# Moving the weight-split subtractions of a streamed mixture of experts from VectorE to GpSimd

## The chip, the cores and the metric

The kernel runs on one core of a Trainium2 chip. The metric is the device time of one execution in microseconds (us), lower is better. The core has TensorE (PE, its weight loads are shown as PEld), VectorE (DVE), ScalarE (ACT), GpSimd (POOL) and SyncE (SP, which here only issues DMAs). Each works through its own list of instructions in the order written, and they wait for each other through semaphores.

## The reference, cut to what matters

The program is a chain of two convolution-like attentions, a plain attention, a one-expert-per-token feed-forward layer, another attention and a last feed-forward layer with eight routed experts, four per token, and one shared expert. The change lies in the last layer:

```python
def _L3_ffn_ref(x, Wg, routing_bias, W1, W2, W3, Ws1, Ws2, Ws3):
    E, K = (8, 4); B, S, D = (4, 256, 256); H = D * 2 * 4 // 3      # H = 682
    gate = jnp.einsum('bsd,ed->bse', x, Wg) + routing_bias
    _, top_idx = jax.lax.top_k(gate, K)
    ...                                                              # softmax over the four picked
    out = _swiglu(x, Ws1, Ws2, Ws3)                                  # the shared expert
    h1 = jnp.einsum('bsd,ehd->ebsh', x, W1)
    h2 = jnp.einsum('bsd,ehd->ebsh', x, W2)
    eo = jnp.einsum('ebsh,edh->ebsd', jax.nn.sigmoid(h1) * h1 * h2, W3)
    return out + jnp.einsum('ebsd,bse->bsd', eo, weights)
```

There are 2048 tokens of 256 features. A float32 product is made of three products of a "high" and a "low" half: `high = round(v)`, `low = v - high`, and high·high + high·low + low·high. So every weight tile has to be split before TensorE may use it, and this split is what the change moves.

## The kernel before, in words

The last stage is `streamed` (L1551), about the last quarter of the program. Tokens have been sorted by expert into 39 packs of 256 rows, each pack with one expert. For pack `i` the stage loads the expert's weights (up weights `up_raw`, 128 x 2560, and down weights `down_raw`, 128 x 1280; two slots each, used in turn), splits them, and computes the hidden layer in `n_h` = 5 steps `m` of 128 hidden units. The step counter over all packs is `c = 5 i + m`.

The order on each engine is written out by hand:

- TensorE, per step: `make_hidden(i, m)` (12 matmuls of 256 columns, recorded at L89, into the PSUM bank of parity `c % 2`), in step 1 also four transposes of the next pack's tokens (L1659), then `use_hidden` of two steps back (6 matmuls, L1683). `make_hidden` waits at L1669 for the low half of its own up-weight tile, and at L1666 for the `hidden` product of two steps back, which frees its bank.
- ScalarE, per step: the silu of this step's hidden bank (L1734), the high half of this step's down tile (L1721), and the high half of the *next* pack's up tile `m` (`high_up(i + 1, m)`, L1713). In step 2 the high half of the next tokens (L1705) comes first.
- VectorE, per step: `hidden` = up half times silu (L1771, one input in PSUM, one in SBUF), its high half by a cast (L1775), its low half (L1777, both inputs in SBUF), the low half of the down tile (L1748, both inputs in SBUF), and the low half of the *next* pack's up tile `m` (`low_up(i + 1, m)`, L1753, both inputs in SBUF). In step 2 also the copy of the previous pack's result out of PSUM (`take_out`, L1760) and the low half of the next tokens (`low_x`, L1743, one input in PSUM).
- GpSimd: two casts of row numbers in step 1 (`take_ids`, L1800) and two scattering DMAs of the previous pack's result in steps 3 and 4 (`scatter`, L1806).
- SyncE: the weight loads, two packs ahead, each after the split that used its slot last is done.

One up tile `m` is not a contiguous piece of the 2560 columns: `up()` (L1586) addresses four pieces of 128 columns, at `m*128`, `640 + m*128`, `1280 + m*128` and `1920 + m*128`. `tile_of` (L1593) picks just these four pieces.

Of the kernel before, what the change touches and what calls it, by code (L numbers as in the profile page):

```python
# [18 lines left out]
ALU = mybir.AluOpType  # L19
ACT = mybir.ActivationFunctionType  # L20
# [7 lines left out]
KD = D // P  # L28
# [1522 lines left out]
def streamed(nc, G, name, w, n_h, packs, scr_x, scr_y, out):  # L1551
# [13 lines left out]
    with Phase(nc, name) as ph:  # L1565
# [24 lines left out]
        def down(r, a, m):  # L1590
            return SD[:, r, a, m * D:(m + 1) * D]

        def tile_of(weights, m):  # L1593
            return weights.rearrange("p (w m n) -> p w m n", w=2 * KD, m=n_h)[:, :, m, :]

        def turned():
            return ps[:, 2, :].rearrange("p (k t) -> p k t", k=KD)

# [3 lines left out]
        with nc.Block() as block:  # L1602
# [48 lines left out]
            @block.tensor  # L1651
            def _(pe):
                def turn_x(i):
                    pe.wait_ge(x_loaded[i % RINGX], 16 * (i // RINGX + 1))
                    if i:
                        pe.wait_ge(S["x_lo"], i)
                    for j in range(HALVES):
                        for k in range(KD):
                            last = pe.transpose(turned()[:, k, j * P:(j + 1) * P],  # L1659
                                                XT[:, i % RINGX, j, k * P:(k + 1) * P], ident[:])  # L1660
                    last.then_inc(S["x_turned"], 1)

                def make_hidden(i, m):
                    c = i * n_h + m
                    if c >= 2:
                        pe.wait_ge(S["hidden"], c - 1)  # L1666
                    if m == 0:
                        pe.wait_ge(S["x_lo"], i + 1)
                    pe.wait_ge(S["up_lo"], c + 1)  # L1669
                    for which in range(2):  # L1670
                        last = split_matmuls(pe, ps[:, c % 2, which * PACK4:(which + 1) * PACK4],
                                             lambda a, k: up(i % 2, a, k, m, which), lambda a, k: XS[:, i % 2, a, k, :], KD)
                    last.then_inc(S["up_done"], 1)

                def use_hidden(i, m):
                    c = i * n_h + m
                    pe.wait_ge(S["g_lo"], c + 1)
                    pe.wait_ge(S["down_lo"], c + 1)
                    if m == 0 and i >= 2:
                        pe.wait_ge(S["y_ready"], i - 1)  # L1680
                    for t in range(HALVES):
                        for n, (a, b) in enumerate(((0, 0), (0, 1), (1, 0))):
                            last = pe.matmul(out_bank(i, t), GS[:, a, c % 2, t * P:(t + 1) * P], down(i % 2, b, m),  # L1683
                                             start=m == 0 and n == 0, stop=m == n_h - 1 and n == 2)
                    last.then_inc(S["used"], 1)

                turn_x(0)
                for i in range(packs):
                    for m in range(n_h):
                        make_hidden(i, m)  # L1690
                        if m == 1 and i + 1 < packs:
                            turn_x(i + 1)
                        c = i * n_h + m - LAG
                        if c >= 0:
                            use_hidden(*divmod(c, n_h))
                for c in range(packs * n_h - LAG, packs * n_h):
                    use_hidden(*divmod(c, n_h))

            @block.scalar
            def _(act):  # L1700
# [4 lines left out]
                    act.activation(XS[:, i % 2, 0], turned(), ACT.Copy).then_inc(S["x_hi"], 1)  # L1705

                def high_up(i, m):
                    r = i % 2
                    if m == 0:
                        act.wait_ge(up_loaded[r], 16 * (i // 2 + 1))  # L1710
                        if i >= 2:
                            act.wait_ge(S["up_done"], (i - 1) * n_h)
                    act.activation(tile_of(SU[:, r, 0], m), tile_of(RU[:, r], m), ACT.Copy).then_inc(S["up_hi"], 1)  # L1713

                def high_down(i, m):
                    r, q = i % 2, slice(m * D, (m + 1) * D)
# [23 lines left out]
            def _(dve):  # L1740
# [6 lines left out]
                    dve.wait_ge(S["down_hi"], i * n_h + m + 1)  # L1747
                    dve.tensor_tensor(SD[:, r, 1, q], RD[:, r, q], SD[:, r, 0, q], ALU.subtract).then_inc(S["down_lo"], 1)  # L1748

                def low_up(i, m):  # L1750
                    r = i % 2
                    dve.wait_ge(S["up_hi"], i * n_h + m + 1)
                    dve.tensor_tensor(tile_of(SU[:, r, 1], m), tile_of(RU[:, r], m), tile_of(SU[:, r, 0], m), ALU.subtract).then_inc(S["up_lo"], 1)  # L1753

                def take_out(i):
                    dve.wait_ge(S["used"], (i + 1) * n_h)
                    if i >= 2:
# [1 line left out]
                    banks = ps[:, 4 + 2 * (i % 2):6 + 2 * (i % 2), 0:D]  # L1759
                    dve.tensor_copy(Y[:, i % 2], banks).then_inc(S["y_ready"], 1)  # L1760

                for m in range(n_h):
                    low_up(0, m)
                low_x(0)
                for i in range(packs):
                    for m in range(n_h):
# [9 lines left out]
                        dve.wait_ge(S["g_hi"], c + 1)  # L1776
                        dve.tensor_tensor(GS[:, 1, c % 2], GF[:, c % 2], GS[:, 0, c % 2], ALU.subtract).then_inc(S["g_lo"], 1)  # L1777
                        low_down(i, m)
                        if i + 1 < packs:
                            low_up(i + 1, m)  # L1780
                        if m == LAG and i:
                            take_out(i - 1)
                        if m == 2 and i + 1 < packs:
# [10 lines left out]

            @block.gpsimd
            def _(pool):
                def take_ids(i):
                    pool.wait_ge(x_loaded[i % RINGX], 16 * (i // RINGX + 1))
                    for j in range(HALVES):
# [2 lines left out]
                def scatter(i, j):  # L1802
# [3 lines left out]
                    pool.indirect_dma_start(scr_y, row, Y[:, i % 2, j, :], None, bounds_check=TOP * TOKENS - 1,  # L1806
                                            oob_is_err=False).then_inc(y_stored[i % 2], 16)

                take_ids(0)
                take_ids(1)  # L1810
                for i in range(packs):
                    for m in range(n_h):
                        if i and m >= n_h - HALVES:
                            scatter(i - 1, m - n_h + HALVES)
                        if m == 1 and i + 2 < packs:
# [474 lines left out]
```

## Time and profile before

| | |
|---|---|
| three executions | 2091.34, 2096.44, 2101.1 us; median 2096.44 us |
| profiled execution | 2091.34 us, its span 2089.4 us |
| busy over the whole span | PE 1575.2 us, DVE 1385.4 us, ACT 704.8 us, POOL 547.7 us |
| mean granted TensorE clock | 0.872 of full speed |

The span is the time from the first to the last instruction in the trace. Busy shares over the whole span mix stages with different limits; the `streamed` stage has to be read by itself. The page's costliest group in it is the 2340 matmuls of `make_hidden` (315.5 us busy, a figure in which pipelined matmuls overlap), and VectorE's 195 `low_up` subtractions take 132.9 us.

### The profile page before, as it was taken

Reading aid. Unit: us, or ns where it says so; the run is one execution under the profiler, and the core shown is the slowest. Engines: PE = TensorE matmul, PEld = TensorE weight load, DVE = VectorE, ACT = ScalarE, POOL = GpSimd, SP = SyncE. Lnnn points to the kernel's source line nnn. Section 1 sums busy time; section 2 is a strip of 40 time slices with the busy share of each in tenths; the row PEclk is TensorE's granted clock in tenths of the full one; section 3 lists DMA queues with packets and bytes.
Section 4 is the critical chain, followed back from the end, with each engine's and each line's share of the span. In section 5 each row is a group of like instructions: output and inputs, shape, how many; then the busy total and the mean of one; then the engine's idle time right before and its main releaser. Section 6 shows DMA issues by size and latency. Waiting matters only on the chain. (4 is left out here: it accounts for less than half of the span.)

```text
span 2089.4 us, 38903 instructions
## 1 busy us (share of the span) xinstructions
PE 1575.2 (75%) x13182; PEld 1219.6 (58%) x13182; DVE 1385.4 (66%) x2823; ACT 704.8 (34%) x1457; POOL 547.7 (26%) x761
## 2 busy tenths in 40 slices
PE   4957568479988477853294899649978999999991
PEld 3536454447765245531163456428868999999990
DVE  4846466656646655653124688565648999999996
ACT  2311012225543143431032256522105555555550
POOL 1521203440002601020331340017861222222210
PEclk8979789769998688985597989969989999999995
DMA  3464634353304533238122543104126566565545
GB/s 108 152 172 136 170 100 128 116 150 111 115 1 133 142 74 71 60 108 277 64 63 75 152 121 101 39 2 149 62 89 223 195 217 205 197 212 211 197 147 201
DMA packets 286764, 274.01 MB, mean 131 GB/s; under 512 B 59033, under 2 KB 263676, under 8 KB 280958
## 3 DMA queue, kind: packets, MB, share of 16 engines
q1 hardware_dynamic: 274647, 249.09, 38.7%
q0 software_dynamic: 8688, 21.16, 2.9%
q10 hardware_dynamic: 3264, 1.57, 0.4%
q8 instruction: 102, 1.67, 0.3%
q14 instruction: 63, 0.52, 0.1%
HBM read 194.74 MB, written 79.35 MB: 131 GB/s over the span
## 5 line engine op out<-in xcount | busy, mean ns | idle before, releaser
L787 DVE TENSOR_REDUCE a_maxima<-psum 128x2 f32<-128x512 f32 x384 | 257.3, 687 | 157.1 <-PE psum L578 89.6
L89 PE MATMUL psum<-e_x_split,e_up_split 128*128 128x256 f32 x2340 | 315.5, 284 | 32.4 <-DVE e_hidden L1771 24.4
L89 PEld LDWEIGHTS psum<-e_x_split,e_up_split 128*128 128x128 f32 x2340 | 292.2, 189 | 40.5 <-DVE e_hidden L1771 31.9
L758 ACT ACTIVATE a_probs<-psum 128x512 f32<-128x512 f32 x384 | 224.8, 598 | 262.3 <-PE psum L600 168.3
L1806 POOL DMA_INDIRECT scr_y<-e_y_pack,e_row_of_slot x78 | 93.8, 1202 | 362.0 <-DVE e_y_pack L1760 350.1
L1683 PE MATMUL psum<-e_down_split,e_hidden_split 128*128 128x256 f32 x1170 | 173.7, 284 | 0.8 <-DVE e_down_split L1748 0.8
L578 PE MATMUL psum<-s_k_stack,s_q_stack 96*128 96x256 bf16 x512 | 123.2, 295 | 41.7 <-DMA a_rel_stack<-scr_r 29.3
L1683 PEld LDWEIGHTS psum<-e_down_split,e_hidden_split 128*128 128x128 f32 x1170 | 152.3, 188 | 1.4 <-DVE e_hidden_split L1777 0.8
L1734 ACT ACTIVATE e_silu<-psum 128x256 f32<-128x256 f32 x195 | 75.1, 385 | 218.1 <-PE psum L89 218.1
L1753 DVE TENSOR_TENSOR e_up_split<-e_up_raw,e_up_split 128x512 fp32r<-128x512 f32 x195 | 132.9, 683 | 14.2 <-ACT e_up_split L1713 14.2
L1039 DVE TENSOR_TENSOR a_products<-psum,mask 128x512 f32<-128x512 f32 x128 | 82.9, 685 | 77.5 <-PE psum L972 77.3
L1713 ACT ACTIVATE e_up_split<-e_up_raw 128x512 fp32r<-128x512 f32 x195 | 121.0, 622 | 20.9 <-DMA e_up_raw<-in_w_ffn 20.8
L96 PE MATMUL psum<-RT,p_w_raw 128*128 128x512 f32 x256 | 116.6, 610 | 13.5 <-PEq L65 13.5
L600 PE MATMUL psum<-s_q_stack,s_k_stack 98*128 98x256 bf16 x512 | 113.7, 276 | 3.2 <-DMA s_q_stack<-a_max_rows 2.4
L89 PE MATMUL psum<-x_split,w_split 128*128 128x512 f32 x384 | 95.2, 399 | 4.7 <-DVEq L1471 4.7
L578 PEld LDWEIGHTS psum<-s_k_stack,s_q_stack 96*128 96x128 bf16 x512 | 46.0, 101 | 89.2 <-DVE a_maxima L787 30.1
L96 PE MATMUL psum<-a_wo_raw,a_context_t 128*128 128x256 f32 x320 | 89.8, 416 | 5.5 <-ACT a_context_t L743 4.3
L96 PEld LDWEIGHTS psum<-RT,p_w_raw 128*128 128x128 f32 x256 | 49.8, 196 | 70.8 <-issue 70.1
L412 POOL TENSOR_TENSOR p_rest<-QF,p_parts 128x512 f32<-128x512 f32 x32 | 38.9, 1220 | 191.3 <-DVE p_parts L391 191.3
L972 PE MATMUL psum<-a_q_stack,a_k_stack 96*128 96x128 bf16 x512 | 46.1, 247 | 56.3 <-DMA a_wo_raw<-in_L_conv_w_out 31.1
L1777 DVE TENSOR_TENSOR e_hidden_split<-e_hidden,e_hidden_split 128x256 fp32r<-128x256 f32 x195 | 83.3, 427 | 6.7
L1771 DVE TENSOR_TENSOR e_hidden<-psum,e_silu 128x256 f32<-128x256 f32 x195 | 80.9, 415 | 3.4 <-ACT e_silu L1734 3.4
(246 smaller groups left out, 3142.7 us busy)
## 6 DMA issues: line engine op xcount, KB each, us to landing
e_up_raw<-in_w_ffn SPq DMA_DIRECT2D x39, 1280.0 KB, 7.7
e_down_raw<-in_w_ffn SPq DMA_DIRECT2D x39, 640.0 KB, 4.1
scr_q<-p_parts SPq DMA_DIRECT2D x40, 384.0 KB, 2.7
scr_k<-p_parts SPq DMA_DIRECT2D x40, 384.0 KB, 2.8
a_q_stack<-scr_q SPq DMA_DIRECT2D x96, 128.0 KB, 2.9
s_q_stack<-scr_q SPq DMA_DIRECT2D x96, 128.0 KB, 2.7
s_k_stack<-scr_k SPq DMA_DIRECT2D x96, 128.0 KB, 2.8
a_k_stack<-scr_k SPq DMA_DIRECT2D x84, 128.0 KB, 3.0
```

Of the source, the lines that this page charges most:

```text
L89: last = eng.matmul(out, lhs(a, k), rhs(b, k), start=i == 0, stop=i == len(terms) - 1)
L96: last = eng.matmul(out, lhs(k), rhs(k), start=k == 0, stop=k == n_k - 1)
L578: last = pe.matmul(s_bank(u)[:, t, :], cols(QS, STACK, slot, u, t, P), cols(KS, STACK, slot, u, 0, SEQ), start=True, stop=not rel)
L600: last = pe.matmul(st_bank(u)[:, t, :], cols(KS, K, slot, u, t, P), cols(QS, K, slot, u, 0, SEQ), start=True, stop=not rel)
L758: act.activation(PB[:, u % PR], st_bank(u), ACT.Exp, scale=0.25).then_inc(S["probs"], 1)
L787: dve.tensor_reduce(MX[:, u // 8, :, u % 8], s_bank(u), AX.X, ALU.max).then_inc(S["s_used"], 1)
L1039: dve.tensor_tensor(PB[:, 2 * p:2 * p + 2], st_bank(p), masks[:].unsqueeze(1).to_broadcast([P, 2, 2, P]), ALU.mult).then_inc(S["masked"], 1)
L1683: last = pe.matmul(out_bank(i, t), GS[:, a, c % 2, t * P:(t + 1) * P], down(i % 2, b, m), start=m == 0 and n == 0, stop=m == n_h - 1 and n ...
L1713: act.activation(tile_of(SU[:, r, 0], m), tile_of(RU[:, r], m), ACT.Copy).then_inc(S["up_hi"], 1)
L1753: dve.tensor_tensor(tile_of(SU[:, r, 1], m), tile_of(RU[:, r], m), tile_of(SU[:, r, 0], m), ALU.subtract).then_inc(S["up_lo"], 1)
L1777: dve.tensor_tensor(GS[:, 1, c % 2], GF[:, c % 2], GS[:, 0, c % 2], ALU.subtract).then_inc(S["g_lo"], 1)
L1806: pool.indirect_dma_start(scr_y, row, Y[:, i % 2, j, :], None, bounds_check=TOP * TOKENS - 1, oob_is_err=False).then_inc(y_stored[i % 2], 16)
```

## The change

The 195 `low_up` subtractions (5 for each of 39 packs) move from VectorE to GpSimd, where `low_up(i + 1, m)` stands at the head of each step. Both the high and the low half of the up weights are now made of contiguous 512-column pieces, `m*512` to `(m+1)*512`, instead of the four 128-column pieces of tile `m`. The five pieces together cover the same 2560 columns, but one piece is no longer one tile, so `make_hidden` now waits at each step until all five pieces of its pack are split.

```diff
-        def tile_of(weights, m):
-            return weights.rearrange("p (w m n) -> p w m n", w=2 * KD, m=n_h)[:, :, m, :]
...
@@ TensorE, make_hidden
-                    pe.wait_ge(S["up_lo"], c + 1)
+                    pe.wait_ge(S["up_lo"], (i + 1) * n_h)
...
@@ ScalarE, high_up
-                    r = i % 2
+                    r, q = i % 2, slice(m * UP, (m + 1) * UP)
...
-                    act.activation(tile_of(SU[:, r, 0], m), tile_of(RU[:, r], m), ACT.Copy).then_inc(S["up_hi"], 1)
+                    act.activation(SU[:, r, 0, q], RU[:, r, q], ACT.Copy).then_inc(S["up_hi"], 1)
...
@@ VectorE
-                def low_up(i, m):
-                    r = i % 2
-                    dve.wait_ge(S["up_hi"], i * n_h + m + 1)
-                    dve.tensor_tensor(tile_of(SU[:, r, 1], m), tile_of(RU[:, r], m), tile_of(SU[:, r, 0], m), ALU.subtract).then_inc(S["up_lo"], 1)
...
-                for m in range(n_h):
-                    low_up(0, m)
...
-                        if i + 1 < packs:
-                            low_up(i + 1, m)
...
@@ GpSimd
+                def low_up(i, m):
+                    r, q = i % 2, slice(m * UP, (m + 1) * UP)
+                    pool.wait_ge(S["up_hi"], i * n_h + m + 1)
+                    pool.tensor_tensor(SU[:, r, 1, q], RU[:, r, q], SU[:, r, 0, q], ALU.subtract).then_inc(S["up_lo"], 1)
...
+                for m in range(n_h):
+                    low_up(0, m)
                 take_ids(0)
                 take_ids(1)
                 for i in range(packs):
                     for m in range(n_h):
+                        if i + 1 < packs:
+                            low_up(i + 1, m)
                         if i and m >= n_h - HALVES:
                             scatter(i - 1, m - n_h + HALVES)
```

On VectorE, before, step 2 of a pack in the middle of the stage, with `e_up_split` the split up weights, `e_down_split` the split down weights, `e_hidden` the hidden product, `e_y_pack` the result of the pack before and `e_x_split` the next tokens:

```order
L1771 TENSOR_TENSOR e_hidden<-psum,e_silu 128x256
L1775 CAST e_hidden_split<-e_hidden 128x256
L1777 TENSOR_TENSOR e_hidden_split<-e_hidden,e_hidden_split 128x256
L1748 TENSOR_TENSOR e_down_split<-e_down_raw,e_down_split 128x256
L1753 TENSOR_TENSOR e_up_split<-e_up_raw,e_up_split 128x4x128
L1760 COPY e_y_pack<-psum 128x512
L1743 TENSOR_TENSOR e_x_split<-psum,e_x_split 128x512
```

and in the changed kernel, where the lines are numbered three to ten lower:

```order
L1761 TENSOR_TENSOR e_hidden<-psum,e_silu 128x256
L1765 CAST e_hidden_split<-e_hidden 128x256
L1767 TENSOR_TENSOR e_hidden_split<-e_hidden,e_hidden_split 128x256
L1745 TENSOR_TENSOR e_down_split<-e_down_raw,e_down_split 128x256
L1752 COPY e_y_pack<-psum 128x512
L1740 TENSOR_TENSOR e_x_split<-psum,e_x_split 128x512
```

The fifth instruction is gone from VectorE, here and in the other four steps; the others stand as they did.

On GpSimd, before, one pack in the middle of the stage:

```order
L1800 CAST e_row_of_slot<-e_x_pack 128x1 x2
L1806 DMA scr_y<-e_y_pack,e_row_of_slot 8192x256 x2
```

and in the changed kernel, for the third pack (the first row holds steps 0 and 1, the third row steps 2 and 3; the split of step 4 stands between the two scatters):

```order
L1788 TENSOR_TENSOR e_up_split<-e_up_raw,e_up_split 128x512 x2
L1793 CAST e_row_of_slot<-e_x_pack 128x1 x2
L1788 TENSOR_TENSOR e_up_split<-e_up_raw,e_up_split 128x512 x2
L1799 DMA scr_y<-e_y_pack,e_row_of_slot 8192x256
L1788 TENSOR_TENSOR e_up_split<-e_up_raw,e_up_split 128x512
L1799 DMA scr_y<-e_y_pack,e_row_of_slot 8192x256
```

GpSimd gets five subtractions of 128 x 512 a pack, the last of them behind the first scatter.

## Rows read from the trace of the kernel before

**Rows 1.** Busy time by stretch: us, busy us of each engine, clock, DMA share, GB/s.
```profile
250.00:300.00 50.00, 38.75 (x560) 31.21 (x560) 29.35 (x46) 4.22 (x11) 5.39 (x28) 0.86 0.45 123
...
1663.00:1711.00 48.00, 45.29 (x376) 44.46 (x375) 45.26 (x108) 26.17 (x64) 11.82 (x16) 1.00 0.60 208
```

**Rows 2.** Timeline, one pack of the stage: start, us, engine, line, operation.
```profile
1702.81 1.69 PE L89 MATMUL psum<-e_x_split,e_up_split 128*128 128x256 f32 x12 [0.69 <-DVE e_hidden L1771]
...
1704.34 0.87 PE L1683 MATMUL psum<-e_down_split,e_hidden_split 128*128 128x256 f32 x6
...
1708.96 0.42 DVE L1771 TENSOR_TENSOR e_hidden<-psum,e_silu 128x256 f32<-128x256 f32 x1
...
1709.48 0.29 DVE L1775 CAST e_hidden_split<-e_hidden 128x256 fp32r<-128x256 f32 x1
...
1709.81 0.43 DVE L1777 TENSOR_TENSOR e_hidden_split<-e_hidden,e_hidden_split 128x256 fp32r<-128x256 f32 x1
...
1710.15 0.42 DVE L1748 TENSOR_TENSOR e_down_split<-e_down_raw,e_down_split 128x256 fp32r<-128x256 f32 x1
1710.49 0.69 DVE L1753 TENSOR_TENSOR e_up_split<-e_up_raw,e_up_split 128x512 fp32r<-128x512 f32 x1
...
1711.09 0.42 DVE L1771 TENSOR_TENSOR e_hidden<-psum,e_silu 128x256 f32<-128x256 f32 x1
...
1714.88 1.69 PE L89 MATMUL psum<-e_x_split,e_up_split 128*128 128x256 f32 x12 [0.68 <-DVE e_hidden L1771]
```

**Rows 3.** Chain that ended last, where TensorE set the pace: start, us, what.
```profile
1571.54 2.94 PE psum L89 x12
...
1861.53 0.71 PE psum L1683 x6
1862.24 1.43 PE psum L89 x12
1864.10 0.70 PE psum L1683 x6
...
2029.30 1.69 PE psum L89 x12
```

**Rows 4.** Timeline, from one `make_hidden` to the high half on ScalarE.
```profile
1709.77 1.59 PE L89 MATMUL psum<-e_x_split,e_up_split 128*128 128x256 f32 x12
...
1711.39 0.39 ACT L1734 ACTIVATE e_silu<-psum 128x256 f32<-128x256 f32 x1 [0.93 <-PE psum L89]
...
1711.98 0.62 ACT L1713 ACTIVATE e_up_split<-e_up_raw 128x512 fp32r<-128x512 f32 x1
```

**Rows 5.** GpSimd's subtraction in the stage ahead: count, duration ns min/median/max.
```profile
L1535 POOL TENSOR_TENSOR h_hidden_split<-h_hidden,h_hidden_split x32: 1276/1307/1335, 1417.1 to 1549.4; 128x512 fp32r<-128x512 f32 x32
```

**Rows 6.** Timeline, GpSimd beside VectorE, stage ahead.
```profile
1481.11 1.00 POOL L1527 DMA_INDIRECT scr_x<-x_rows,slots  x1 [0.17 <-issue]
...
1483.38 1.33 POOL L1535 TENSOR_TENSOR h_hidden_split<-h_hidden,h_hidden_split 128x512 fp32r<-128x512 f32 x1
1483.56 1.45 DVE L1499 CAST h_hidden_split<-h_hidden 128x512 fp32r<-128x512 f32 x1
...
1486.94 0.69 DVE L1495 TENSOR_TENSOR h_hidden<-psum,h_silu 128x512 f32<-128x512 f32 x1 [0.36 <-ACT h_silu L1454]
1487.17 1.32 POOL L1535 TENSOR_TENSOR h_hidden_split<-h_hidden,h_hidden_split 128x512 fp32r<-128x512 f32 x1
```

**Rows 7.** Timeline, GpSimd beside VectorE, an earlier projection.
```profile
1156.33 1.16 POOL L412 TENSOR_TENSOR p_rest<-KF,p_parts 128x512 f32<-128x512 f32 x1 [0.56 <-DVE p_parts L391]
1157.54 0.43 DVE L391 CAST p_parts<-KF 128x512 bf16<-128x512 f32 x1 [1.29 <-ACT KF L364]
1157.88 0.42 DVE L396 CAST p_parts<-p_rest 128x512 bf16<-128x512 f32 x1
1158.04 1.27 POOL L412 TENSOR_TENSOR p_rest<-KF,p_parts 128x512 f32<-128x512 f32 x1 [0.56 <-DVE p_parts L391]
1158.33 1.53 DVE L398 TENSOR_TENSOR p_parts<-p_rest,p_parts 128x512 bf16<-128x512 f32 x1
...
1160.23 0.69 DVE L398 TENSOR_TENSOR p_parts<-p_rest,p_parts 128x512 bf16<-128x512 f32 x1
```

**Rows 8.** Timeline, start of the stage.
```profile
1567.78 3.10 DVE L1753 TENSOR_TENSOR e_up_split<-e_up_raw,e_up_split 128x512 fp32r<-128x512 f32 x5 [14.16 <-ACT e_up_split L1713]
...
1571.54 4.75 PE L89 MATMUL psum<-e_x_split,e_up_split 128*128 128x256 f32 x24 [7.94 <-DVE e_x_split L1743]
```

## Prediction

> **What bounds the kernel now.** The change touches only the last stage, so I read that stage alone. First the busy time by stretch: in 48 us of its middle VectorE is busy 45.26 us and TensorE 45.29 us, GpSimd 11.82 us, at full clock [rows 1]. Two engines look full, so busy time does not say which one leads. The timeline does. From one `hidden` product to the next VectorE takes 1711.09 - 1708.96 = 2.13 us, and its five instructions in between follow each other without a hole: hidden to cast 0.52 (the cast waits for its input), then 0.33, 0.34, 0.34, and 0.60 for `low_up` [rows 2]. TensorE starts a pack at 1702.81 and the next at 1714.88, a period of 12.07 us, and both times it sat idle just before, 0.69 and 0.68 us, for VectorE's `hidden` [rows 2]. VectorE's own sum gives that period: 5 x 2.13 + 2 x 0.6 for the two 512-column instructions of step 2 (0.6 is what `low_up`, of the same width, takes) = 11.85, and some 0.2 of small delays. TensorE, where it leads, needs 1.43 for `make_hidden` and 0.71 for `use_hidden`, and 1.86 from the former's start to the next `use_hidden` where the transposes stand between, so 0.43 for those [rows 3]: 5 x 2.14 + 0.43 = 11.13 us a pack. So VectorE leads, with TensorE 0.9 us a pack behind it. Over the stage the mean period is (2029.30 - 1571.54) / 38 = 12.05 us [rows 3, 8].
>
> **What is removed.** `low_up` leaves VectorE: 0.60 x 5 = 3.0 us a pack, so its own work falls to 11.85 - 3.0 = 8.85 us. Alone that would let TensorE lead and gain 12.05 - 11.13 = 0.92 us a pack, 35 us over 38 packs. That is the ceiling of any gain.
>
> **What is added, 1: a handover with nothing beside it.** Before, the first step of a pack needed only up tile 0, split four steps earlier. Now it needs all five pieces, the last of which is made in step 4 of the pack before. I count from the start of `make_hidden(i, 4)`. Silu starts 1711.39 - 1709.77 = 1.62 later, and ScalarE reaches the end of `high_up` at 1712.60, 2.83 after that start [rows 4]: its list puts the up half last in the step, so it can't come earlier. GpSimd hears of it 0.07 later (a cast ends at 1157.97, GpSimd's subtraction starts at 1158.04) [rows 7]. Its subtraction of this very shape takes 1.31 [rows 5], and TensorE takes another 0.05. So `make_hidden(i + 1, 0)` starts 2.83 + 0.07 + 1.31 + 0.05 = 4.26 us after `make_hidden(i, 4)`, where TensorE has only 2.14 us of work: a hole of 2.1 us in each of 38 packs. From `make_hidden(i, 0)` to `make_hidden(i, 4)` TensorE needs 4 x 2.14 + 0.43 = 8.99, plus 0.10, since the first group after a hole takes 1704.34 - 1702.81 = 1.53 instead of 1.43 [rows 2, 3]. Period: 8.99 + 0.10 + 4.26 = 13.35 us. This is a floor, 1.30 above today's period.
>
> **What is added, 2: the queue on GpSimd.** The fourth subtraction of a pack can start 2.90 after `make_hidden(i, 3)`, which is 0.76 after `make_hidden(i, 4)`; it ends at 2.07. Behind it stands a scatter, 0.17 of issue and 1.00 of work [rows 6], to 3.24, while the fifth subtraction was ready at 2.90: 0.34 us late. `take_ids` in step 1 and the second scatter in step 4 come where nothing waits closely for GpSimd: 0. GpSimd is busy 11.82 us in 48 now [rows 1], 3.0 a pack; with 5 x 1.31 that makes 9.5 us a pack, so by itself it is not a bound.
>
> **What is added, 3: GpSimd and VectorE in each other's way.** No row of this stage shows a GpSimd subtraction beside these VectorE instructions, but earlier stages do. A VectorE subtraction with two inputs in SBUF takes 0.69 alone and 1.53 when GpSimd's subtraction (1158.04 to 1159.31) is under way; it ends 0.55 after that. A cast from SBUF to SBUF beside one takes 1.45 and ends 0.30 after it [rows 6, 7]. The `hidden` product, with one input in PSUM, takes its usual 0.69 across the start of a GpSimd subtraction [rows 6]. And GpSimd's own 1.27 beside a cast that had begun before it, against 1.16 for the one ahead of it, says that the wait goes both ways. So in each step the cast, the `e_hidden` low half and the down low half (1.0 us together) take turns with 1.31 us of GpSimd; `hidden` and the two instructions of step 2 do not.
> The Trainium skill says the same in other words, "SBUF — State Buffer", section "Who interferes with whom": a VectorE instruction in a two-port mode, or with two inputs in SBUF against a GpSimd instruction that reads SBUF, shares one port pair with it, and whoever starts second is blocked until the first is done. By this rule the move buys little: time taken from VectorE comes back as time in which VectorE stands. Without it the sum would stop at the two terms above, 13.7 us a pack; the rows of the earlier stages bear it out.
> I lay one pack out from its start at 0. VectorE is free until 1.96 (silu of step 0 over), does hidden, cast and low half to 3.2; GpSimd, ready at 2.9, then runs to 4.5; the down half waits and ends at 4.9. `hidden` of step 1 is 0.75 late, that of step 2 too. In step 2 copy and `low_x` come on top, so `hidden` of step 3 is done near 11.6 instead of 9.2. TensorE has slack for this: it wants the `hidden` of step 1 at 6.9, of step 2 at 9.0, and that of step 3 only at the next pack's start, after 13. So no stall in the middle of the pack. What stays are the turns near its end: the fourth subtraction waits about 0.3 for a low half under way and the fifth up to 0.3 more, and both are in the handover chain; the first is partly swallowed by the queue of part 2. Bounds: 0 (they never meet) to 0.8 (each waits for two instructions of 0.4). I take 0.4, since in the layout both meet one.
>
> **What is added, 4: the first pack.** VectorE now does its five low halves in 3.10 us right behind ScalarE [rows 8]; GpSimd needs 5 x 1.31 = 6.55, so the last comes 3.4 us later, of which `low_x` (0.6, now on the free VectorE) hides 0.6: +2.8 us, once.
>
> **What changes at no cost.** ScalarE's halves are 512 columns as before, in one piece instead of four. I take 0.62 for both; ScalarE is busy 26.17 of 48 us [rows 1], so only the last one of a pack, inside the chain, could move anything. SyncE's weight loads wait for the same count of low halves and are issued two packs ahead. The last pack has no `low_up` and runs as before.
>
> **The sum.** Period 13.35 + 0.34 + 0.40 = 14.1 us against 12.05. 38 x 2.05 = 78, + 2.8 = 81 us. The profiled execution took 2091.34 us; with 81 it is 2172. The median of the three executions shown is 5.1 us above it, and against that I state the forecast: 2177 us.
>
> **Rivals.**
> *The handover alone* (14%). The engines hardly meet, and the period stays at 13.35 to 13.7: 38 x 1.3 to 1.65 + 2.8 = 52 to 65 us, 2149 to 2162. For it: GpSimd starts many subtractions while VectorE is in `hidden`. Against it: the rows with 1.45 and 1.53.
> *VectorE and GpSimd become one queue* (13%). If nothing of GpSimd's 6.55 us fell beside `hidden`, `low_x` or idle time, a pack would take 8.85 + 6.55 + 0.2 = 15.6 us; half way there is 14.9. 38 x 2.8 to 3.6 + 2.8 = 110 to 138 us, 2206 to 2234. It decides once `hidden` comes over 1.9 us late in mid-pack, for then TensorE stalls there too. For it: the layout has VectorE already 2.4 us late in step 3.
> *TensorE's clock drops* (9%). The new hole is 2.1 to 2.9 us in each 14. In a stretch where TensorE was busy 38.75 of 50 us the granted clock was 0.86, a mixture of full (2.4 GHz) and half (1.2 GHz) [rows 1]. Cold, at the start of this stage, the first group of 12 matmuls took 2.94 us against 1.43 [rows 3]. If one group and a half a pack ran so, 38 x 1.7 = 65 us more: 2242. Against it: a `make_hidden` stream is much denser than that stretch's small matmuls.
> *Faster* (3%). The fifth split comes before TensorE asks, so that the hole is empty, and VectorE's 3.0 us are gained: the period falls to TensorE's 11.13, - 35 + 2.8, 2064 us. It decides if the chain of 4.26 us were under 2.14. Each of its parts but 0.12 us is a row, and ScalarE can't run ahead, as its silu of the step stands first: hence 3%.
>
> **How the numbers follow.** Forecast 60%, at 2177, its own range 2164 to 2200. With the rivals above, 14 + 13 + 9 + 3% and 1% for anything near no change. The range 2149 to 2226 leaves out the clock case, the upper end of the one-queue case and the gain. A measurement of this kernel tells about 0.5% (10 us) from no change: faster 3%, within 1%, slower 96%.
>
> **What would show it.** In the profile of the changed kernel TensorE's idle time before `make_hidden` has GpSimd's `e_up_split` as releaser, 38 times, 2 to 3 us each, and starts of packs stand 14.1 us apart; GpSimd's subtractions read about 1.3 us each; VectorE's cast or low halves read up to 1.5 us where they took 0.29 to 0.43; the chain that ended last runs PE, ACT, POOL at the end of each pack. Clock 1.00 in mid-stage. I am wrong if that idle time is named by VectorE's `hidden` (one queue), if it is under 1.5 us, or if the clock there is below 1.00.

## The result: 110 us slower

The changed kernel takes 2205.24 us (2202.09 to 2207.64, 4 runs) against 2095.24 us for the kernel before (2091.34 to 2101.1, 4 runs on the same chip): a ratio of 1.0522, 95% interval 1.0493 to 1.0551. The forecast was 2177 us, + 81; the time lies in its range, and it was missed by 28 us.

From the page of the changed kernel, the costliest groups of the stage (busy us, mean ns of one, idle before and its releaser):

```profile
span 2203.4 us, 38903 instructions
...
L89 PE MATMUL psum<-e_x_split,e_up_split 128*128 128x256 f32 x2340 | 342.5, 300 | 103.7 <-POOL e_up_split L1788 103.7
...
L1788 POOL TENSOR_TENSOR e_up_split<-e_up_raw,e_up_split 128x512 fp32r<-128x512 f32 x195 | 261.0, 1339 | 214.7 <-ACT e_up_split L1710 213.7
...
L1767 DVE TENSOR_TENSOR e_hidden_split<-e_hidden,e_hidden_split 128x256 fp32r<-128x256 f32 x195 | 138.8, 712 | 6.7
...
L1765 DVE CAST e_hidden_split<-e_hidden 128x256 fp32r<-128x256 f32 x195 | 111.6, 572 | 28.0 <-PE psum L1680 10.4
...
L1745 DVE TENSOR_TENSOR e_down_split<-e_down_raw,e_down_split 128x256 fp32r<-128x256 f32 x195 | 128.3, 658 | 0.0
```

The waits that were announced are there. TensorE now waits for GpSimd's `e_up_split`, 103.7 us in 39 waits; the first, at the stage's start, is 10.31 us, so 2.46 us is left for each of the 38 others. In the kernel before, the same three VectorE groups read:

```profile
L1777 DVE TENSOR_TENSOR e_hidden_split<-e_hidden,e_hidden_split 128x256 fp32r<-128x256 f32 x195 | 83.3, 427 | 6.7
L1748 DVE TENSOR_TENSOR e_down_split<-e_down_raw,e_down_split 128x256 fp32r<-128x256 f32 x195 | 81.4, 417 | 0.0
L1775 DVE CAST e_hidden_split<-e_hidden 128x256 fp32r<-128x256 f32 x195 | 66.1, 339 | 20.6 <-DVE e_hidden L1771 0.5 <-PE psum L1683 0.5
```

VectorE lost its 132.9 us of `low_up`, but its cast and its two low halves grew from 66.1 + 83.3 + 81.4 = 230.8 us to 111.6 + 138.8 + 128.3 = 378.7 us: 148 us came back as time in which they stand.

One handover in the timeline of the changed kernel (start, us, engine, operation, idle before), from the last `make_hidden` of a pack to the first of the next, which answers to [rows 2] and [rows 4]:

```profile
1811.57 1.59 PE L89 MATMUL psum<-e_x_split,e_up_split 128*128 128x256 f32 x12
...
1812.35 1.29 POOL L1788 TENSOR_TENSOR e_up_split<-e_up_raw,e_up_split 128x512 fp32r<-128x512 f32 x1 [0.85 <-ACT e_up_split L1710]
...
1813.20 0.39 ACT L1731 ACTIVATE e_silu<-psum 128x256 f32<-128x256 f32 x1 [0.93 <-PE psum L89]
...
1813.79 0.62 ACT L1710 ACTIVATE e_up_split<-e_up_raw 128x512 fp32r<-128x512 f32 x1
1813.89 1.01 POOL L1799 DMA_INDIRECT scr_y<-e_y_pack,e_row_of_slot  x1 [0.25 <-issue]
...
1814.74 1.75 DVE L1745 TENSOR_TENSOR e_down_split<-e_down_raw,e_down_split 128x256 fp32r<-128x256 f32 x1
1814.94 1.27 POOL L1788 TENSOR_TENSOR e_up_split<-e_up_raw,e_up_split 128x512 fp32r<-128x512 f32 x1
1816.35 1.74 PE L89 MATMUL psum<-e_x_split,e_up_split 128*128 128x256 f32 x12 [2.48 <-POOL e_up_split L1788]
```

`make_hidden` of step 4 starts at 1811.57, silu at 1813.20, the fifth high half ends at 1814.41, but GpSimd is in a scatter until 1814.90; its fifth subtraction ends at 1816.21 and TensorE goes on at 1816.35. The down half on VectorE (1814.74, 1.75 us instead of 0.42) stands behind that subtraction. GpSimd's own two subtractions take 1.29 and 1.27 us, their usual length: in this handover VectorE waits for GpSimd, and GpSimd doesn't wait for VectorE.

What was not in the sum is in TensorE's own speed. The chain that ended last holds, at the starts of packs (start, us, what):

```profile
1846.89 1.68 PE psum L89 x12
1860.75 1.75 PE psum L89 x12
1863.79 2.28 PE psum L89 x12
1876.13 2.90 PE psum L89 x12
1891.27 1.67 PE psum L89 x12
```

and three stretches of 50 us in the middle (us, busy us of PE, PEld, DVE, ACT, POOL, then the granted clock):

```profile
1700.00:1750.00 50.00, 42.52 (x313) 41.99 (x312) 39.95 (x72) 21.33 (x53) 29.55 (x29) 0.88 0.53 183
...
1800.00:1850.00 50.00, 40.24 (x309) 39.62 (x309) 40.93 (x76) 21.48 (x53) 31.36 (x31) 0.93 0.46 156
1850.00:1900.00 50.00, 42.63 (x332) 42.10 (x332) 43.13 (x74) 22.70 (x56) 32.03 (x32) 0.93 0.53 182
```

The granted clock is 0.88 to 0.93 where it was 1.00 [rows 1]: in two packs of three it falls from 2.4 to 1.2 GHz beside the hole. A group of 12 matmuls at a pack's start then takes 2.90 us instead of 1.68, or the second one 2.28 instead of 1.43. Starts of packs stand 13.85 us apart where it doesn't fall (14.02 the first time) and 15.1 to 15.4 where it does. I count 13 short and 25 long ones; the mean of all 38 is 14.80.

So the span's 114.0 us are: 38 x (14.80 - 12.05) = 104.5, of which 38 x (13.85 - 12.05) = 68.4 is the hole and 36.1 the clock; 2.4 the later first pack (a first wait of 10.31 instead of 7.94 us [rows 8]); and 7 of earlier stages, which the change doesn't touch. These 7 are scatter between executions: the code ahead of the stage is the same in all 13 profiled kernels of this document, and ScalarE's first high half of the stage starts anywhere from 1564.8 to 1576.3 us in them, at 1567.1 before and at 1574.4 in the changed kernel.

### The profile page after: what moved, and what is told of

Read it like the earlier page. It is cut to its first block and busy times, and to the rows that moved or that the text cites. A ratio compares the mean times of both kernels' runs of the same rounds, so it can differ in the third digit from the quotient of the medians.

```text
span 2203.4 us, 38903 instructions
## 1 busy us (share of the span) xinstructions
PE 1618.1 (73%) x13182; PEld 1262.8 (57%) x13182; DVE 1422.0 (65%) x2628; ACT 704.8 (32%) x1457; POOL 798.5 (36%) x956
## 5 line engine op out<-in xcount | busy, mean ns | idle before, releaser
L89 PE MATMUL psum<-e_x_split,e_up_split 128*128 128x256 f32 x2340 | 342.5, 300 | 103.7 <-POOL e_up_split L1788 103.7
L89 PEld LDWEIGHTS psum<-e_x_split,e_up_split 128*128 128x128 f32 x2340 | 319.7, 206 | 110.8 <-issue 87.9
L1788 POOL TENSOR_TENSOR e_up_split<-e_up_raw,e_up_split 128x512 fp32r<-128x512 f32 x195 | 261.0, 1339 | 214.7 <-ACT e_up_split L1710 213.7
L1680 PE MATMUL psum<-e_down_split,e_hidden_split 128*128 128x256 f32 x1170 | 183.5, 295 | 0.8 <-DVE e_down_split L1745 0.8
L1680 PEld LDWEIGHTS psum<-e_down_split,e_hidden_split 128*128 128x128 f32 x1170 | 163.1, 201 | 1.0 <-DVE e_hidden_split L1767 1.0
L1767 DVE TENSOR_TENSOR e_hidden_split<-e_hidden,e_hidden_split 128x256 fp32r<-128x256 f32 x195 | 138.8, 712 | 6.7
L1765 DVE CAST e_hidden_split<-e_hidden 128x256 fp32r<-128x256 f32 x195 | 111.6, 572 | 28.0 <-PE psum L1680 10.4
L1745 DVE TENSOR_TENSOR e_down_split<-e_down_raw,e_down_split 128x256 fp32r<-128x256 f32 x195 | 128.3, 658 | 0.0
L883 POOL COPY a_v_image<-v 128x128 f32 (+1 forms) x64 | 18.5, 295 | 243.2 <-PE psum L634 243.0
```

The costliest lines, as they stand in the source:

```text
L89: last = eng.matmul(out, lhs(a, k), rhs(b, k), start=i == 0, stop=i == len(terms) - 1)
L1765: dve.tensor_copy(GS[:, 0, c % 2], GF[:, c % 2]).then_inc(S["g_hi"], 1)
L1788: pool.tensor_tensor(SU[:, r, 1, q], RU[:, r, q], SU[:, r, 0, q], ALU.subtract).then_inc(S["up_lo"], 1)
```

## The experiments

All were run beside the kernel before; the time of that one is given with each group.

**Group 1** (before: 2094.41 us)

**The subtractions on GpSimd, but tile by tile.** Diff against the changed kernel:

```diff
-                    pe.wait_ge(S["up_lo"], (i + 1) * n_h)
+                    pe.wait_ge(S["up_lo"], c + 1)
...
-                    act.activation(SU[:, r, 0, q], RU[:, r, q], ACT.Copy)
+                    act.activation(tile_of(SU[:, r, 0], m), tile_of(RU[:, r], m), ACT.Copy)
...
-                    pool.tensor_tensor(SU[:, r, 1, q], RU[:, r, q], SU[:, r, 0, q], ALU.subtract)
+                    pool.tensor_tensor(tile_of(SU[:, r, 1], m), tile_of(RU[:, r], m), tile_of(SU[:, r, 0], m), ALU.subtract)
```

> The subtractions stay on GpSimd, but both halves are made in the four 128-column pieces of tile m again and make_hidden waits for its own tile only. The handover at a pack's start is gone, the turns between GpSimd and VectorE stay. Theory (handover and clock make the loss, the turns are hidden in the hole): no TensorE idle time with GpSimd's e_up_split as releaser, clock 1.00 in mid-stage, and a period set by VectorE's 8.85 us of work plus the GpSimd time that does not fall beside `hidden`, 12.0 to 12.6 us a pack, so 2095 to 2120 us. Rival 1 (the turns alone cost the 110 us): 2190 us or more. Rival 2 (no turns at all): TensorE leads at 11.1 us a pack, 2060 to 2065 us.

2108.92 us, ratio 1.0063 (1.0044 to 1.0082). The theory's case. No hole is left and the clock is 1.00:

```profile
1750.00:1850.00 100.00, 93.26 (x746) 89.55 (x745) 94.25 (x176) 51.67 (x126) 73.87 (x73) 1.00 0.57 196
```

So of the 110 us, 96 come with the five-piece wait and the contiguous pieces that force it (ScalarE's high half takes 0.62 us in either form, so the form alone costs nothing there), and 14 with the move to GpSimd itself, where 35 was the most that it could gain. VectorE is busy 94.25 of 100 us here, as full as before the change, though 3.0 us a pack of its work is gone.

**The five-piece wait on VectorE.** Diff against the kernel before:

```diff
-                    pe.wait_ge(S["up_lo"], c + 1)
+                    pe.wait_ge(S["up_lo"], (i + 1) * n_h)
...
@@ the same contiguous pieces in high_up and in VectorE's low_up
```

> The subtractions stay on VectorE; only the pieces are contiguous and make_hidden waits for all five. The handover alone, with GpSimd out of it. By the order on VectorE the fifth low half ends 2.01 + 0.05 + 0.52 + 0.33 + 0.34 + 0.34 + 0.68 = 4.3 us after the start of make_hidden(i, 4), so the period is 8.99 + 0.10 + 4.3 = 13.4 us at full clock: 2095 + 38 x 1.35 = 2146 us. With the clock low after two holes of three, as in the changed kernel, 0.95 us a pack more: 2182 us. Rival (the loss is made by GpSimd's slower subtraction and the turns): within 10 us of before.

2253.16 us, ratio 1.0748 (1.0726 to 1.0769): slower still than the changed kernel, and 71 us over the upper of my two numbers (2182). The rival falls, since GpSimd has no part in it, but my price was too low. Its timeline at a pack's end:

```profile
1802.08 0.42 DVE L1771 TENSOR_TENSOR e_hidden<-psum,e_silu 128x256 f32<-128x256 f32 x1
1802.60 0.53 DVE L1775 CAST e_hidden_split<-e_hidden 128x256 fp32r<-128x256 f32 x1
...
1803.84 0.68 DVE L1753 TENSOR_TENSOR e_up_split<-e_up_raw,e_up_split 128x512 fp32r<-128x512 f32 x1
...
1804.67 2.90 PE L89 MATMUL psum<-e_x_split,e_up_split 128*128 128x256 f32 x12 [3.51 <-DVE e_up_split L1753]
```

I had taken VectorE as free when the silu of step 4 ends (1800.88), but it was still busy with step 3 after the two long instructions of step 2, and began `hidden` at 1802.08. The hole is 3.52 us, the short periods are 14.9 us, the mean is 16.13; the clock falls here too, and 28 of the 38 periods are over 16 us. With the five-piece wait there, moving the subtraction to GpSimd is a gain of 48 us. The two halves of the change do not simply add: by tile the move costs 14 us.

**Work in the hole.** Diff against the changed kernel (12 matmuls that compute nothing of use, into a free PSUM bank):

```diff
+    FILL = 12
...
+                    if m == 0 and i:
+                        for _ in range(FILL):
+                            pe.matmul(ps[:, 3, 0:PACK4], XS[:, i % 2, 0, 0, 0:P], XS[:, i % 2, 0, 0, :], start=True, stop=True)
                     pe.wait_ge(S["up_lo"], (i + 1) * n_h)
```

> The changed kernel with 12 matmuls of 256 columns more in each hole (1.4 us in a hole of 2.46 us), ahead of the wait for the split, into a PSUM bank that nothing reads. If the low clock in 24 of 38 packs is caused by the hole, the clock is 1.00 in mid-stage, every period is 13.85 us, and the time is 2205 - 36 = 2169 us. Rival (the clock falls for another reason, or the slow packs have another cause): 2205 us or a little more.

2163.83 us, ratio to before 1.0323 (1.0303 to 1.0343): 41 us less than the changed kernel, with more work in it. The wait is down to 0.55 us, all 38 periods lie between 13.75 and 13.92 us, and the clock stays:

```profile
1750.00:1850.00 100.00, 95.07 (x774) 92.19 (x773) 94.20 (x159) 48.29 (x119) 65.58 (x67) 1.00 0.54 184
```

It was the hole that let the clock fall, and the clock's share is about 36 us (38 x 0.95), as counted above. Of the other 5 us, 2 are a period 0.06 us shorter (13.79 us in the mean instead of 13.85), as TensorE now starts 0.05 us after the split instead of 0.14; the rest is no more than scatter. The expectation counted 24 slow packs; it is 25.

**GpSimd beside VectorE, nobody waiting.** Diff against the kernel before (the result is not used; `X` is only read in the packs; the wait at the end keeps it off the buffer's later use):

```diff
+                def beside(i, m):
+                    n = (i - 1) * n_h + m
+                    pool.wait_ge(S["up_hi"], i * n_h + m + 1)
+                    if n >= 4:
+                        pool.wait_ge(spared, n - 3)
+                    spare = YB[:, n % 4].rearrange("p a b n -> p (a b n)")
+                    two = X[:, 0:2, :].rearrange("p t n -> p (t n)")
+                    pool.tensor_tensor(spare[:, 0:512], two, two, ALU.subtract).then_inc(spared, 1)
...
+                        if i + 1 < packs:
+                            beside(i + 1, m)
```

> The kernel before, with a GpSimd subtraction of the same shape (both inputs in SBUF, its result used by nothing) at the place where low_up stands in the changed kernel; nobody waits for it before the stage's end. It shows the turns by themselves. If they cost what the earlier stages' rows say, VectorE's cast and its three two-input subtractions (1.6 us a step) take turns with 1.2 to 1.3 us of GpSimd, the period grows from 12.05 to 14.4 to 16.5 us, and the time is 2185 to 2265 us. Rival (the engines do not block each other here): within 5 us of before.

2246.08 us, ratio 1.0711 (1.068 to 1.0742). 152 us for 190 instructions whose results nobody uses: 0.8 us each. Group lines of 1600 to 2000 us:

```profile
L1779 DVE TENSOR_TENSOR e_hidden_split<-e_hidden,e_hidden_split 128x256 fp32r<-128x256 f32 x124 | 117.5, 948 | 4.3
L1755 DVE TENSOR_TENSOR e_up_split<-e_up_raw,e_up_split 128x512 fp32r<-128x512 f32 x125 | 85.0, 680 | 0.0
L1750 DVE TENSOR_TENSOR e_down_split<-e_down_raw,e_down_split 128x256 fp32r<-128x256 f32 x124 | 72.5, 585 | 0.0
...
L1806 POOL TENSOR_TENSOR e_y_back<-x_tokens 128x512 f32<-128x512 f32 x125 | 139.7, 1117 | 116.5 <-ACT e_up_split L1715 115.3
```

The low half of `hidden` takes 948 ns instead of 427, the down half 585 instead of 417, and the cast 448 instead of 339: together 0.8 us a step. VectorE stands for 0.8 of GpSimd's 1.1 us, and as VectorE leads in this kernel, the whole of it is paid.

**Group 2** (before: 2094.84 us)

**The high half first.** Diff against the changed kernel, on ScalarE:

```diff
+                        if i + 1 < packs:
+                            high_up(i + 1, m)
                         act.wait_ge(S["up_done"], c + 1)
...                                                       # silu, high_down
-                        if i + 1 < packs:
-                            high_up(i + 1, m)
```

> The changed kernel with one move on ScalarE: the high half of the next pack's piece m comes ahead of the silu of step m instead of behind it. make_hidden still waits for all five pieces. ScalarE then makes the fifth high half without waiting for make_hidden(i, 4), so the fifth low half should be done before TensorE asks, and the hole closes although the wait and the contiguous pieces stay. Theory (what costs is that the fifth piece is released by silu of step 4): no holes, clock 1.00, about what the by-tile version measured, 2109 us, +- 10. Rival (the wait for all five pieces costs by itself, wherever they are made): still 2180 us or more.

2187.07 us, ratio 1.0448 (1.0423 to 1.0473). This went the rival's way, and the timeline shows a cause that neither had:

```profile
1800.51 0.62 ACT L1710 ACTIVATE e_up_split<-e_up_raw 128x512 fp32r<-128x512 f32 x1
...
1801.22 0.68 DVE L1752 COPY e_y_pack<-psum 128x512 f32<-128x512 f32 x1
...
1802.75 1.01 POOL L1799 DMA_INDIRECT scr_y<-e_y_pack,e_row_of_slot  x1 [2.40 <-DVE e_y_pack L1752]
...
1803.26 2.10 DVE L1767 TENSOR_TENSOR e_hidden_split<-e_hidden,e_hidden_split 128x256 fp32r<-128x256 f32 x1
...
1803.80 1.27 POOL L1788 TENSOR_TENSOR e_up_split<-e_up_raw,e_up_split 128x512 fp32r<-128x512 f32 x1
1805.21 1.67 PE L89 MATMUL psum<-e_x_split,e_up_split 128*128 128x256 f32 x12 [2.49 <-POOL e_up_split L1788]
```

The fifth high half ended at 1801.13, but on GpSimd a scatter stood ahead of the fifth subtraction, and it waited 2.40 us for VectorE's copy of the finished pack. A hole of the same size came from the queue. The 18 us against the changed kernel are the clock's: the short periods are 13.84 us as there, and 18 of 38 are long instead of 25.

**The scatters last.** Diff against the changed kernel, on GpSimd:

```diff
-                        if i and m >= n_h - HALVES:
-                            scatter(i - 1, m - n_h + HALVES)
+                        if i and m == n_h - 1:
+                            for j in range(HALVES):
+                                scatter(i - 1, j)
```

> The changed kernel with both scatters on GpSimd behind the fifth subtraction of the pack instead of one on each side. It takes the queue term, 0.34 us a pack, out of the handover, and nothing else: the shortest period goes from 13.85 to 13.5 us, the hole from 2.46 to 2.1 us, 2205 - 13 = 2192 us if the clock falls as often as before; down to 2156 us if the shorter hole keeps the clock at 1.00. Rival (the queue is hidden, the fifth subtraction waits for VectorE anyway): 2205 us.

2163.19 us, ratio 1.0329 (1.0293 to 1.0366). The hole is 2.22 us instead of 2.46, nearly all periods are 13.59 us instead of 13.85, and the clock is 1.00 in most of the stage (0.98 in one stretch of 100 us), with only three periods of 15 us. A scatter moved by one place gives 42 us, 10 from the shorter handover (38 x 0.26) and the rest from the clock. The handover now reads:

```profile
1800.72 0.62 ACT L1710 ACTIVATE e_up_split<-e_up_raw 128x512 fp32r<-128x512 f32 x1
...
1801.33 0.43 DVE L1767 TENSOR_TENSOR e_hidden_split<-e_hidden,e_hidden_split 128x256 fp32r<-128x256 f32 x1
1801.41 1.46 POOL L1788 TENSOR_TENSOR e_up_split<-e_up_raw,e_up_split 128x512 fp32r<-128x512 f32 x1 [0.83 <-ACT e_up_split L1710]
...
1803.02 1.66 PE L89 MATMUL psum<-e_x_split,e_up_split 128*128 128x256 f32 x12 [2.22 <-POOL e_up_split L1788]
```

The fifth subtraction follows its high half by 0.07 us, where it was 0.53 late in the timeline of the changed kernel, but it now starts while VectorE's low half is under way and takes 1.46 us instead of 1.27. Taking the queue out gives 0.44 us in the median of the packs, and a turn of 0.18 takes its place: that makes the 0.26.

**GpSimd writing only.** Diff against the kernel before: `beside` as above, with

```diff
+                    pool.memset(spare[:, 0:1408], 0.0).then_inc(spared, 1)
```

> The kernel before with a GpSimd memset of 128 x 1408 (about 1.3 us, it reads nothing) beside each step, nobody waits for it. With subtractions in its place the time was 2246 us. If only GpSimd's reads block VectorE's two-input subtractions, these keep their 0.42 and 0.68 us and the cast alone grows where it meets a memset, under 1 us a step: 2095 to 2200 us. Rival (any GpSimd instruction blocks them as well): 2240 us or more.

2100.92 us, ratio 1.0026 (1.0008 to 1.0044), 10 runs. GpSimd is as long at work (1284 ns each), yet VectorE's two-input subtractions are as short as ever; from the groups of 1600 to 2000 us, with two rows of a timeline:

```profile
L1755 DVE TENSOR_TENSOR e_up_split<-e_up_raw,e_up_split 128x512 fp32r<-128x512 f32 x165 | 112.9, 684 | 0.0
L1779 DVE TENSOR_TENSOR e_hidden_split<-e_hidden,e_hidden_split 128x256 fp32r<-128x256 f32 x165 | 70.2, 426 | 5.6
...
L1777 DVE CAST e_hidden_split<-e_hidden 128x256 fp32r<-128x256 f32 x165 | 57.9, 351 | 17.0
...
L1805 POOL MEMSET e_y_back<- 128x1408 f32 x166 | 213.1, 1284 | 81.2 <-ACT e_up_split L1715 81.2
...
1802.70 1.27 POOL L1805 MEMSET e_y_back<- 128x1408 f32 x1 [1.06 <-ACT e_up_split L1715]
...
1803.70 0.42 DVE L1777 CAST e_hidden_split<-e_hidden 128x256 fp32r<-128x256 f32 x1
```

Here two-input subtractions are blocked by a GpSimd instruction that reads SBUF and not by one that only writes it. The cleanest pair is the down half that starts while GpSimd's instruction is under way: 1.26 us in the mean of 25 beside subtractions, 0.42 in the mean of 22 beside memsets. All 165 up low halves overlapped a memset and kept 684 ns. This is what the Trainium skill says in "SBUF — State Buffer", section "Who interferes with whom", for VectorE instructions with two SBUF inputs; the traces agree.
The cast is another matter. 66 of these 165 casts began during a memset, most of them near its end, and these read 0.44 us in the mean against 0.29 for the others; the one shown ends 0.15 us after its memset. The Trainium skill, in the same section of "SBUF — State Buffer", has a cast in a two-port mode contend with GpSimd and blocks whoever issues second; these rows agree.

**One tile in five on GpSimd, placed.** Diff against the kernel before:

```diff
@@ TensorE and SyncE: tile 2 has a semaphore of its own, up_lo2
+                    if m == 2:
+                        pe.wait_ge(S["up_lo2"], i + 1)
...
@@ VectorE
-                        if i + 1 < packs:
+                        if i + 1 < packs and m != 2:
                             low_up(i + 1, m)
...
@@ GpSimd, in step 2
+                def low_up_2(i):
+                    r = i % 2
+                    pool.wait_ge(S["up_hi"], i * n_h + 3)
+                    if i:
+                        pool.wait_ge(S["down_lo"], (i - 1) * n_h + 3)
+                    pool.tensor_tensor(tile_of(SU[:, r, 1], 2), tile_of(RU[:, r], 2), tile_of(SU[:, r, 0], 2), ALU.subtract).then_inc(S["up_lo2"], 1)
```

> The kernel before with one of the five subtractions of a pack on GpSimd, that of tile 2, by tile, held back until VectorE has done the down half of step 2, so that it runs beside the copy out of PSUM, `low_x` and the next `hidden` (1.6 us), which do not take turns with GpSimd. VectorE's work falls from 11.85 to 11.25 us a pack, TensorE's is 11.13. Theory: period 11.3 us, 2094 - 38 x 0.75 = 2066 us, which is faster than both kernels. Rival (GpSimd's reads block these three too): VectorE loses up to 1.3 us and gains 0.6, 2094 + 38 x 0.7 = 2120 us.

2072.5 us, ratio 0.9906 (0.9885 to 0.9928): 1% faster than the kernel before, a small gain but clear of the noise, and 6 us above the theory's 2066, as the period is 11.49 us instead of 11.3. The subtraction runs beside instructions with at most one SBUF input, and these keep their lengths:

```profile
1811.26 0.68 DVE L1764 COPY e_y_pack<-psum 128x512 f32<-128x512 f32 x1
1811.49 1.29 POOL L1807 TENSOR_TENSOR e_up_split<-e_up_raw,e_up_split 128x512 fp32r<-128x512 f32 x1 [7.16 <-DVE e_down_split L1752]
1811.86 0.68 DVE L1747 TENSOR_TENSOR e_x_split<-psum,e_x_split 128x512 fp32r<-128x512 f32 x1
```

**Group 3** (before: 2095.71 us)

**Both moves.** The changed kernel with the high half first and the scatters last, the two diffs above together.

> The changed kernel with both moves: the high half ahead of the silu, and both scatters behind the fifth subtraction. With the high half first alone the time was 2187 us, since the fifth subtraction then stood behind a scatter that waits for VectorE's copy out of PSUM. With both moves nothing late stands ahead of the fifth subtraction. Theory: no hole over 0.5 us, clock 1.00, the by-tile version's 2109 us, +- 10, though all five pieces are waited for. Rival (the wait for all five costs by itself): still 2150 us or more.

2127.45 us, ratio 1.0161 (1.0117 to 1.0205). The GpSimd hole at a pack's start is gone, the clock is 1.00, and 78 of the 110 us are back with the five-piece wait still in the code; so that wait costs by what releases the fifth piece, not by itself. It is 18 us above the by-tile version, 8 outside my bound. Of the 18, 10 lie in the packs (12.81 us in the mean instead of 12.54), 3 in the first pack, which still waits for all five pieces, and 5 ahead of the stage, where the code is the same. Those in the packs have a reason in the timeline:

```profile
1803.49 0.98 POOL L1799 DMA_INDIRECT scr_y<-e_y_pack,e_row_of_slot  x1 [0.30 <-issue]
...
1803.90 3.28 DVE L1765 CAST e_hidden_split<-e_hidden 128x256 fp32r<-128x256 f32 x1
1804.48 2.54 POOL L1788 TENSOR_TENSOR e_up_split<-e_up_raw,e_up_split 128x512 fp32r<-128x512 f32 x2
...
1808.12 0.94 PE L1680 MATMUL psum<-e_down_split,e_hidden_split 128*128 128x256 f32 x6 [1.54 <-DVE e_down_split L1745]
```

GpSimd, late from two scatters, did two subtractions back to back. The cast began during the second scatter and stood 3.28 us, through the rest of it and through both subtractions.

**Tile 0 at once instead of tile 2.** As the one-tile kernel, with tile 0 and without the wait for `down_lo`.

> As the kernel with one tile in five on GpSimd (2072.5 us), but tile 0 in place of tile 2 and started as soon as its high half is there, beside VectorE's cast and two-input subtractions. VectorE gains the same 0.6 us a pack but is held up to 1.3. Theory (the place decides): the period is 0.3 to 0.9 us a pack longer than with tile 2, 2084 to 2107 us. Rival (any place does): 2070 to 2076 us.

2111.04 us, ratio 1.008 (1.0053 to 1.0107): 39 us behind the same kernel with tile 2, 4 us over my bound. VectorE's down half reads 1.50 us beside the subtraction instead of 0.42, so it loses 1.1 us a pack and gains 0.6. The place decides.

**The copy of the finished pack on ScalarE.** The one-tile kernel with `take_out` moved:

```diff
-                    dve.tensor_copy(Y[:, i % 2], banks).then_inc(S["y_ready"], 1)
+                    act.activation(Y[:, i % 2], banks, ACT.Copy).then_inc(S["y_ready"], 1)
```

> The kernel with tile 2 on GpSimd (2072.5 us), with the copy of the finished pack out of PSUM moved from VectorE to ScalarE, which is busy about 57 us of 100. VectorE's work falls to 10.65 us, TensorE's 11.13 leads. Expected 38 x 0.1 to 0.3 us less: 2060 to 2070 us. Rival (TensorE leads already): 2070 to 2075 us.

2063.12 us, ratio 0.9841 (0.9799 to 0.9883), the best of all. TensorE is the bound, and its period is 11.14 us, where the sum had 11.13:

```profile
1650.00:1950.00 300.00, 300.00 (x2529) 299.72 (x2528) 281.20 (x670) 188.94 (x457) 97.08 (x134) 1.00 0.65 222
```

## Where the prediction was right and where not

- **What bounds the kernel before**: right. VectorE led by 0.9 us a pack; relieved of 1.2 us a pack at no cost to anyone, the kernel gained 33 us and TensorE led, where 35 was named as the ceiling.
- **The handover**: right in place, and near in size. From `make_hidden(i, 4)` to the next pack 4.78 us were measured (1811.57 to 1816.35), where the sum had 4.26 + 0.34 + 0.40 = 5.00. Silu's start came 1.63 after, against 1.62, and the high half's end 2.84 after, against 2.83.
- **The queue on GpSimd**: it was there, and larger than summed. The fifth subtraction starts 0.51 us after its high half in the median of the packs (0.53 in the one shown), of which 0.07 is the usual delay: 0.44 us against 0.34.
- **The turns at the pack's end**: wrong, 0 instead of 0.40. The fourth subtraction starts 0.08 us after its high half and takes 1.30 us, the fifth takes 1.28, in the median: neither waits for VectorE. The scatter moves the fifth past VectorE's low half, and only where the scatter was taken away did a turn appear, 0.18 us. The turns that there are stand on VectorE's side, off the handover. Most of what is left of the period's 0.50 us over the floor of 13.35 is TensorE's own start, 0.14 us after the split instead of 0.05.
- **No stall in mid-pack**: right. In the pack whose end is shown above `make_hidden` starts at 1802.50, 1804.72, 1807.29, 1809.43 and 1811.57, 9.07 us from first to last, where the sum had 8.99 + 0.10. All in all the full-clock period was forecast at 14.1 and is 13.85, so 38 x 0.25 = 10 us too much.
- **The first pack**: 2.4 us against 2.8.
- **The clock: wrong.** This is the step that made the forecast 28 us short: 36 us of clock less the 10 us summed too much above make 26. It was a rival at 9%, priced at 65 us and set at nothing in the sum; it came true in 25 of 38 packs at 1.4 us each, 36 us. The argument against it, that this stage's matmuls are denser than those of the stretch with 0.86, does not hold: TensorE is busy 40 to 43 of 50 us here, more than the 38.75 there, and the clock fell all the same. The filler experiment shows that the hole is the cause.
- **The rival of the single queue** did not come about: TensorE's idle time names GpSimd's split in all 39 waits.
- **The mechanisms as told by rows of earlier stages** held here, cast and two-input subtraction blocked (up to 1.75 us), one-PSUM-input product not (0.41 us also where it started beside GpSimd's subtraction). That the two engines "take turns" by one instruction did not hold where GpSimd had a second one ready.

What stays open: why the clock falls after a hole of 2.46 us in two packs of three and after one of 2.22 us hardly ever. The two kernels differ only by that quarter of a microsecond and by the order of the scatters, and no run here varied the hole's length alone between these two. Its length can't be the whole answer: with the high half first, full-clock packs start with holes of the same 2.47 us, and 18 of 38 periods are long instead of 25.

## What to carry to other kernels

When a wait is widened from one piece to all, find what releases the last piece and what stands ahead of that releaser in each queue; the cost is a chain, and it can be closed by moving one instruction. A subtraction that goes from VectorE to GpSimd was gained here only where VectorE meanwhile ran instructions with at most one SBUF input and no cast from SBUF to SBUF, so move as much as fits there and no more. A hole in TensorE is dearer than its length, since the clock may fall with it: price both.

## What the runs showed that was not expected

- A hole of 2.46 us every 13.85 us let the granted clock fall from 2.4 to 1.2 GHz in 25 of 38 packs, and a hole of 2.22 us every 13.59 us in three; with matmuls of no use in it, in none.
- GpSimd's subtractions, back to back behind a scatter, can hold a waiting VectorE cast through both, 3.28 us in all, where turns by one had been seen.
- A GpSimd memset of 1.28 us beside each step cost 6 us in all, a GpSimd subtraction of 1.12 us 152 us.
- Taking the scatter out of the handover removed a wait of 0.44 us and put a turn of 0.18 us in its place: what stands in a queue can also keep an instruction out of another one's way.
